# Second attention of an audio tower: score products read 32 rows of a strip in place of 17

## The chip, the cores and the metric

The program runs on one core of a Trainium2 chip. The metric is device time in microseconds (us), from the first to the last instruction and the little that lies around them; lower is better. TensorE (PE, with its weight loads as PEld) does the matrix products, VectorE (DVE), ScalarE (ACT) and GpSimd (POOL) the element work, SyncE (SP) issues most transfers. TensorE's clock is granted to it by the chip at one of two levels, 1.2 and 2.4 GHz; the profile tells the share granted, so 0.50 is 1.2 GHz throughout and 1.00 is 2.4 GHz throughout.

## What is computed

An input of 16 sequences of 375 frames and 128 channels goes through a convolution (371 frames are left) and four layers, each an attention and a feed-forward part. All of it is one program, stage after stage. The change lies in the attention of the second layer:

```python
H, dh = (NUM_HEAD, D // NUM_HEAD)        # 8 heads of 16
Q = x @ Wq.T + bq                        # K and V alike
Q = Q.reshape(B * H, L, dh)              # a flat reshape: rows of 16 numbers, 371 to a head
attn = jax.nn.softmax(jnp.einsum('bqd,bkd->bqk', Q, K) * scale, axis=-1)
context = jnp.einsum('bqk,bkd->bqd', attn, V)
out = context.reshape(B, L, D) @ Wo.T + bo
out = layernorm(out + x) * gamma + beta
```

## The kernel before

**Layout.** Heads are only 16 wide. Each head has a strip of 32 partitions of its own in the tiles `qT`, `kT` and `qmax`, four heads to a tile: head `g` of a half `b` begins at partition `32 * g`. Of a strip, 17 rows are in use (`FIELD = D1 + 1 = 17`): 16 numbers and one more row, which carries minus the row's largest score beside a 1 on the other side. The other 15 rows hold zeros: GpSimd clears the whole of the tile `qk` once at the stage's start, writes 17 columns of each head's 32 into it (lines 848 to 851), and TensorE transposes whole 128-column fields of it, zeros included, from where ScalarE copies them to `qT`, `kT` and `qmax`.

**Loops.** `attention1_stage` runs over 16 sequences, here called rows of the stage. A row has 12 steps (`STEPS`): four pairs of heads by three tiles of 128 positions (128, 128 and 115). In each step TensorE does

- `direct`: for the two heads of a pair, a product of `qT` (weights, 128 columns) with `kT` (371 columns) into two banks (line 958); VectorE then takes the largest of each row (line 1096, `at_qk<-psum`);
- `turned`: the same scores the other way round, nine steps later, with `kT` as weights and `qmax` (queries with minus the largest score in row 17) as the moving operand (line 978); ScalarE takes the exponential (line 1036);
- in steps 4 and 10, `weigh`: 12 products of the exponentials with `v`, over 128 (or 115) partitions, into strips of 32 output rows (line 991);
- small jobs through one bank: transposes of `qk` fields, of outputs and of `ctok` (line 908), the projections `proj0` to `proj2` (line 922) and the output product `y` (line 943).

Each product in float32 shows as two matmul records in the trace. Where `direct` has heads 0 and 1, `turned` has heads 2 and 3 in the same step (and the reverse), so the two together use all four strips of 32 rows of the array.

**Order.** All engines follow a fixed program order, held together by semaphores. In step 8 of a row stands `ctx`, the transposes of `ctok`: these wait until the context of an earlier row has been written to memory and read back in another shape. That chain of transfers begins with the projections: SyncE stores the projected tokens, waits, issues six loads of them in the flat shape (line 879), stores half of the context (line 900), waits for both halves, and only then loads `ctok` (lines 886, 888).

Of the kernel before, what the change touches and what calls it, by code (L numbers as in the profile page):

```python
# [737 lines left out]
FIELD = D1 + 1  # L738
# [4 lines left out]
def attention1_stage(nc, chip, dram, xn):  # L743

    with ExitStack() as ctx:
# [52 lines left out]
        def uses(i, kind, name):  # L798

            if kind == "mid":  # L800
                return len(MISC) * i - 1 + MISC.index(name)
            return sum(len(in_row(r, "edge")) for r in range(-1, i)) + in_row(i, kind).index(name)
# [5 lines left out]
        def group(hp):  # L808
            return hp // 2, [2 * (hp % 2), 2 * (hp % 2) + 1]

        def lagged(s):

            return (s - BEFORE) // QT % PAIRS, s % QT, 0 if s >= BEFORE else -1
# [90 lines left out]
        def _(pe):  # L904
# [41 lines left out]
            def direct(i, kind, par, s):  # L946

                hp, t = divmod(s, QT)
                b, groups = group(hp)
                if hp % 2 == 0 and t == 0:  # L950
                    pe.wait_ge(misc_kept, uses(i - 1, "edge" if isinstance(i, int) and i - 1 < 2 else "mid", f"k{b}") + 1)
                if kind == "mid" or STEPS * i + s - 2 - BEFORE >= 0:
                    pe.wait_ge(exp_done, STEPS * i + s - 2 - BEFORE + 1)
                elif s >= 3:
                    pe.wait_ge(max_done, s - 2)
                for e, g in enumerate(groups):
                    at = slice(32 * g, 32 * g + FIELD)
                    mm = nc.tensor.matmul(PAIR[2 * s % 3][:, e, 0:T], qT[at, par, b, t * P:(t + 1) * P],  # L958
                                          kT[at, par, b, 0:T])
                mm.then_inc(direct_done, 1)  # L960

            def turned(i, kind, par, s):

                hp, t, back = lagged(s)
                b, groups = group(hp)
                n = P if t < QT - 1 else LAST
                if s == BEFORE:
                    pe.wait_ge(misc_kept, uses(i, kind, "max0") + 1)
                if s == QT:
                    pe.wait_ge(misc_kept, uses(i, kind, "max1") + 1)  # L970
                if isinstance(i, int) and i == NB:
                    pe.wait_ge(max_done, STEPS * NB)
                    pe.wait_ge(exp_done, STEPS * i + s - 3 - BEFORE + 1)
                else:
                    pe.wait_ge(max_done, STEPS * i + s)
                for e, g in enumerate(groups):
                    at = slice(32 * g, 32 * g + FIELD)
                    mm = nc.tensor.matmul(PAIR[(2 * s + 1) % 3][0:n, e, 0:T],  # L978
                                          kT[at, par if back == 0 else 1 - par, b, t * P:t * P + n], qmax[at, b, 0:T])
                mm.then_inc(turned_done, 1)  # L980
# [14 lines left out]
            def row(i, kind, par):  # L995
                for s in range(STEPS):
                    for name in at_step(s)[:1]:
                        misc(i, kind, par, name)
                    if there(i, kind, 0):
                        direct(i, kind, par, s)  # L1000
                    if there(i, kind, lagged(s)[2]):
                        turned(i, kind, par, s)
                    if s == 4 and there(i, kind, -1):
                        weigh(i, kind, par, 0)
                    if s == 10 and there(i, kind, -1):
                        weigh(i, kind, par, 1)
                    for name in at_step(s)[1:]:
                        misc(i, kind, par, name)
# [2079 lines left out]
```

## Time and profile before

| | |
|---|---|
| median of 3 runs | 4902.63 us (4899.17 to 4907.45) |
| the profiled execution | 4898.67 us, its span 4896.9 us |
| mean granted TensorE clock over the span | 0.903 |
| PE busy | 4000.5 us (82%), 23175 matmul records |
| DVE, ACT, POOL busy | 56%, 46%, 23% |
| the stage of the change | from about 864 to 1445 us in the span |

Matmuls overlap, and their ends are modelled, so a busy PE is not a PE at its peak. "Idle before" and "waits" name what ended an engine's idle time. The granted clock is given for any stretch that is asked for.

### The profile page before, as it was taken

To read this page: it belongs to the slowest core of one execution; us is meant where nothing else is said; L and a number is where in the kernel's file an instruction comes from. 1 tells how busy PE (TensorE), PEld (TensorE's weight loads), DVE (VectorE), ACT (ScalarE), POOL (GpSimd) and SP (SyncE) were. 2 spreads that over 40 slices of the span, in tenths; PEclk is the share of its full clock that TensorE was granted. 3 is DMA by queue.
4 is the path that set the end of the run, shared out by engine and by line. 5 is a ranking of instruction groups with operands and counts; after the bars stand their busy time and mean duration, and the time that the engine had idled before them with its cause. 6 is when DMAs were issued, how large, how long until landed. Compare 5 with 4: busy or idle time off the path is not lost. (4 is left out here: it accounts for less than half of the span.)

```text
span 4896.9 us, 79258 instructions
## 1 busy us (share of the span) xinstructions
PE 4000.5 (82%) x23175; PEld 2477.9 (51%) x23175; DVE 2754.1 (56%) x8262; ACT 2243.4 (46%) x5399; POOL 1146.0 (23%) x1644
## 2 busy tenths in 40 slices
PE   7999995788885999889999999983277777488595
PEld 4555552333333555446666666651266666256353
DVE  0566665344433222446666666646399999265464
ACT  2565553233443333244454454533277777144242
POOL 0333330100002600612222222210411111400635
PEclk8999997687876999889999999996699999698797
DMA  3300000222210211210000000001111111100233
GB/s 111 130 0 0 0 0 0 50 52 50 56 26 16 82 35 35 68 49 1 1 1 1 1 1 1 1 11 34 42 49 49 48 48 45 44 1 1 82 87 91
DMA packets 258520, 171.58 MB, mean 35 GB/s; under 512 B 126529, under 2 KB 237555, under 8 KB 257139
## 3 DMA queue, kind: packets, MB, share of 16 engines
q1 hardware_dynamic: 221410, 113.04, 8.2%
q0 software_dynamic: 20736, 48.07, 3.3%
q10 hardware_dynamic: 16128, 7.35, 0.5%
q8 instruction: 137, 2.24, 0.2%
q14 instruction: 109, 0.89, 0.1%
HBM read 110.89 MB, written 73.71 MB: 38 GB/s over the span
## 5 line engine op out<-in xcount | busy, mean ns | idle before, releaser
L2625 ACT ACTIVATE spl_line<-spl_hn,spl_dicept,spl_dslope 128x128 f32<-128x128 f32 x1008 | 399.9, 480 | 89.3 <-ACT spl_y L2613 58.0
L2584 PE MATMUL psum<-spl_table,spl_part 128*128 128x128 f32 x3584 | 420.4, 276 | 0.0
L2584 PEld LDWEIGHTS psum<-spl_table,spl_part 128*128 128x128 f32 x3584 | 411.1, 193 | 0.2 <-issue 0.2
L2680 DVE SCALAR_TENSOR_TENSOR spl_part<-spl_hn,spl_line 128x128 f32<-128x128 f32 x1792 | 371.1, 283 | 0.1
L1803 PE MATMUL psum<-at_both 128*128 128x128 f32 (+2 forms) x1536 | 329.7, 358 | 0.2 <-DVE at_bent L1924 0.2
L1096 DVE TENSOR_REDUCE at_qk<-psum 128x2 f32<-128x742 f32 x192 | 178.5, 931 | 266.4 <-PE psum L958 265.3
L438 POOL TENSOR_SCALAR at_probs<-at_probs,at_inverse 128x371 f32<-128x371 f32 x384 | 218.9, 589 | 394.4 <-DVE at_inverse L594 394.4
L1947 POOL TENSOR_SCALAR at_probs<-at_probs,at_inverse 128x128 f32<-128x128 f32 (+2 forms) x384 | 193.9, 517 | 468.0 <-DVE at_inverse L1911 460.3
L1803 PEld LDWEIGHTS psum<-at_both 128*128 128x128 f32 x1536 | 246.0, 190 | 111.0 <-issue 56.1
L555 ACT ACTIVATE at_probs<-at_probs,at_negmax 128x371 f32<-128x371 f32 x384 | 228.8, 597 | 157.5 <-DVE at_negmax L583 157.5
L1840 ACT ACTIVATE at_both<-psum 128x256 f32<-128x256 f32 (+2 forms) x192 | 114.6, 597 | 403.1 <-DVE at_both L1889 403.1
L1465 PE MATMUL psum<-moe,ex_xT 128*128 x480 | 270.0, 645 | 0.6 <-DVE ex_lin L1554 0.3
L1567 DVE TENSOR_TENSOR ex_hid<-psum,ex_silu 128x512 f32<-128x512 f32 x120 | 83.0, 692 | 309.9 <-PE psum L1471 309.9
L605 DVE COPY at_probsT<-psum 128x768 f32<-128x768 f32 x192 | 183.9, 958 | 129.6 <-PE psum L498 128.5
L583 DVE CUSTOM_DVE_ANT_0 at_probs<-psum,w_shut 128x371 f32<-128x371 f32 x384 | 191.7, 537 | 95.7 <-PE psum L481 95.6
L1036 ACT ACTIVATE at_probsT<-psum 128x742 f32<-128x742 f32 (+1 forms) x192 | 151.1, 789 | 177.5 <-PE psum L978 177.3
L2542 POOL DMA_INDIRECT spl_table<-in_tile_rows,table_row x112 | 107.1, 956 | 532.1 <-ACT spl_y L2613 524.7
L1433 PEld LDWEIGHTS psum<-moe,ex_hT 128*128 128x128 f32 x1440 | 179.1, 191 | 95.8 <-issue 94.2
L1385 POOL DMA_INDIRECT part_x<-moe_xtok,moe_row x192 | 188.0, 979 | 146.8 <-POOLq L2864 88.9
L1433 PE MATMUL psum<-moe,ex_hT 128*128 x1440 | 213.9, 285 | 4.1 <-ACT ex_hT L1494 1.1
L1916 DVE COPY at_probsT<-psum 128x768 f32<-128x768 f32 (+2 forms) x192 | 131.4, 684 | 146.4 <-PE psum L1819 146.3
L2670 DVE TENSOR_SCALAR spl_line<-spl_hn,spl_dslope,spl_dicept 128x128 f32<-128x128 f32 x784 | 210.8, 356 | 4.2 <-ACT spl_hn L2606 3.8
(404 smaller groups left out, 8792.7 us busy)
## 6 DMA issues: line engine op xcount, KB each, us to landing
ex_xs<-part_x SPq DMA_DIRECT2D x240, 64.0 KB, 1.9
part_y<-ex_y SPq DMA_DIRECT2D x240, 64.0 KB
flat_qkv<-at_tok SPq DMA_DIRECT2D x48, 256.0 KB, 2.0
at_flat<-flat_qkv SPq DMA_DIRECT2D x96, 100.0 KB, 2.4
part_x<-in_zeros SPq DMA_DIRECT2D x17, 512.0 KB, 11.5
sorted_x<-in_zeros SPq DMA_DIRECT2D x14, 512.0 KB, 26.1
spl_xs<-sorted_x SPq DMA_DIRECT2D x112, 64.0 KB, 1.7
sorted_y<-spl_y ACTq DMA_DIRECT2D x112, 64.0 KB, 1.5
```

The source lines that it names most:

```text
L438: ins = nc.gpsimd.tensor_scalar(prow, prow, inverse[:, s % RING, e:e + 1], 1.0, ALU.mult, ALU.mult)
L555: nc.scalar.activation(prow, prow, ACT.Exp, scale=-1.0, bias=negmax[:, s % RING, e:e + 1], accum_out=rowsum[:, s % RING, e:e + 1]).then_in ...
L583: nc.vector.tensor_tensor_reduce(probs[:, s % RING, e, 0:T], S[s % 2][:, e, 0:T], chip.shut[:, 2 * P - t * P:2 * P - t * P + T], -1.0, 3e3 ...
L1385: nc.gpsimd.indirect_dma_start(chip.part_x[h], bass.IndirectOffsetOnAxis(ap=moe.row[:, j:j + 1], axis=0), moe.xtok[:, j // 2, :], None).th ...
L1433: mm = nc.tensor.matmul(Y[:, 0:P], hT[:, n % 2, f * P:(f + 1) * P], down, start=(f == 0), stop=(f == F - 1))
L1465: nc.tensor.matmul(A[n % 2][:, :], xT[:, n % 2, :], first).then_inc(gate_done, 1)
L1803: mm = nc.tensor.matmul(SU[:, e, 0:(j + 1) * P], both[:, q % 2, j, e, (u - j) * P:(u - j + 1) * P], both[:, q % 2, j, e, near(j):CH], star ...
L1947: ins = nc.gpsimd.tensor_scalar(prow, prow, inverse[:, r % RING, e:e + 1], 1.0, ALU.mult, ALU.mult)
L2584: mm = nc.tensor.matmul(Y[k % 2][:, 0:P], part[:, k % 2, g, :], table[:, k, P:2 * P], start=(at == 0), stop=(at == GRID - 1))
L2625: nc.scalar.activation(line[:, k % 2, g, :], hn[:, k % 2, :], ACT.Identity, scale=dslope[:, k % 2, g:g + 1], bias=dicept[:, k % 2, g:g + 1 ...
L2670: ins = nc.vector.tensor_scalar(line[:, j, g, :], hn[:, j, :], dslope[:, j, g:g + 1], dicept[:, j, g:g + 1], ALU.mult, ALU.add)
L2680: nc.vector.scalar_tensor_tensor(out=part[:, j, g, :], in0=hn[:, j, :], scalar=g / GRID, in1=line[:, j, g, :], op0=ALU.is_ge, op1=ALU.mult ...
```

## The change

Both kinds of score product read 32 rows of the strip, in place of 17. Weights and moving operand both gain 15 rows of zeros, so the sums are the same. Nothing else is edited; the instructions of every engine, their order, their waits and the place of each product in the array (a tile of 32 rows by 128 columns, at rows 0, 32, 64 or 96) stay as they were.

```diff
@@ direct
                 for e, g in enumerate(groups):
-                    at = slice(32 * g, 32 * g + FIELD)
+                    at = slice(32 * g, 32 * g + 32)
                     mm = nc.tensor.matmul(PAIR[2 * s % 3][:, e, 0:T], qT[at, par, b, t * P:(t + 1) * P],
                                           kT[at, par, b, 0:T])
@@ turned
                 for e, g in enumerate(groups):
-                    at = slice(32 * g, 32 * g + FIELD)
+                    at = slice(32 * g, 32 * g + 32)
                     mm = nc.tensor.matmul(PAIR[(2 * s + 1) % 3][0:n, e, 0:T],
                                           kT[at, par if back == 0 else 1 - par, b, t * P:t * P + n], qmax[at, b, 0:T])
```

## Rows read from the trace of the kernel before

The tables of stretches have these columns: the stretch, its length in us, then busy us and (x instructions) of PE, PEld, DVE, ACT and POOL, the granted clock, the DMA share and GB/s.

**Rows 1.** Busy time and clock, two stages.

```profile
147.00:751.00 604.00, 587.80 (x3391) 336.07 (x3390) 384.95 (x1143) 351.70 (x993) 222.53 (x394) 1.00 0.04 13
...
864.00:1445.00 581.00, 493.15 (x2859) 203.26 (x2859) 228.27 (x319) 214.22 (x335) 39.70 (x98) 0.76 0.21 49
```

**Rows 2.** Waits in 870 to 1440: in total, times, longest.

```profile
PE psum L908 <- DMA at_ctok<-flat_ctx: 45.3, 13, 4.5
```

**Rows 3.** Busy time and clock by stretch inside the stage.

```profile
884.00:931.00 47.00, 44.90 (x157) 18.06 (x157) 19.10 (x23) 9.74 (x16) 3.51 (x9) 0.50 0.22 60
932.00:938.00 6.00, 5.59 (x45) 2.62 (x37) 4.04 (x6) 3.17 (x5) 0.00 (x0) 1.00 0.18 19
938.00:945.00 7.00, 7.00 (x44) 2.47 (x43) 1.86 (x2) 2.76 (x5) 0.00 (x0) 0.56 0.00 0
...
962.80:1382.50 419.70, 354.04 (x2156) 146.26 (x2148) 172.30 (x241) 162.02 (x254) 28.26 (x72) 0.80 0.22 51
...
1314.30:1327.80 13.50, 11.13 (x51) 4.59 (x55) 3.41 (x4) 3.81 (x6) 0.00 (x0) 0.50 0.11 19
...
1396.20:1440.40 44.20, 42.76 (x273) 17.52 (x269) 15.36 (x23) 21.69 (x33) 0.55 (x1) 0.81 0.12 18
```

**Rows 4.** Stretches again, of line 991 alone: us, PE (x), PEld (x), PEclk.

```profile
884.00:925.00 41.00, 0.00 (x0) 0.00 (x0) 0.50 0.17 52
925.00:931.90 6.90, 3.94 (x24) 0.99 (x24) 0.50 0.49 102
932.00:938.50 6.50, 0.00 (x0) 0.00 (x0) 1.00 0.16 17
966.00:976.00 10.00, 0.00 (x0) 0.00 (x0) 0.50 0.10 11
976.00:979.70 3.70, 3.31 (x24) 0.98 (x24) 0.50 0.00 0
```

**Rows 5.** Timeline of PE at the first norm stage behind: start, us, line, tiles, records.

```profile
1484.24 5.69 PE L161 MATMUL psum<-hT,w_centre 128*128 128x512 f32 x8 [5.20 <-PEq L137]
```

**Rows 6.** Timeline of PE, 1315 to 1329 us, its clock at 0.50.

```profile
1315.77 0.90 PE L908 MATMUL psum<-w_ident,at_ctok 128*128 128x128 f32 x3 [3.33 <-DMA at_ctok<-flat_ctx]
...
1318.97 0.99 PE L958 MATMUL psum<-at_kT,at_qT 17*128 17x371 f32 x2
...
1320.77 1.65 PE L943 MATMUL psum<-at_ctxT,w_a_wo 128*128 128x384 f32 x2
1323.32 0.90 PE L908 MATMUL psum<-w_ident,at_qk 128*128 128x128 f32 x3 [0.90 <-DVE xnT L1078]
1324.15 0.99 PE L958 MATMUL psum<-at_kT,at_qT 17*128 17x371 f32 x2
...
1325.70 3.14 PE L991 MATMUL psum<-at_probsT,at_v 128*32 128x371 f32 x24
```

**Rows 7.** Timeline of PE, 1331 to 1343 us, its clock at 1.00.

```profile
1331.54 0.91 PE L922 MATMUL psum<-w_a_w,at_x 128*128 128x384 f32 x2 [0.92 <-ACT at_kT L1025]
1332.38 0.58 PE L958 MATMUL psum<-at_kT,at_qT 17*128 17x371 f32 x2
...
1333.22 0.55 PE L908 MATMUL psum<-w_ident,at_qk 128*128 128x128 f32 x3
1333.69 0.89 PE L958 MATMUL psum<-at_kT,at_qT 17*128 17x371 f32 x4
...
1340.39 2.08 PE L991 MATMUL psum<-at_probsT,at_v 128*32 128x371 f32 x24
```

**Rows 8.** Timeline of PE at the stage's start, clock at 0.50.

```profile
887.13 2.84 PE L958 MATMUL psum<-at_kT,at_qT 17*128 17x371 f32 x8
...
904.58 0.99 PE L978 MATMUL psum<-at_qmax,at_kT 17*128 17x371 f32 x2
```

**Rows 9.** Weight loads of 17 and of 32 rows: ns least, median, most.

```profile
L958 PEld LDWEIGHTS psum<-at_kT,at_qT x768: 181/184/333, 887.1 to 1422.0; 17*128 17x128 f32 x192
...
L2105 PEld LDWEIGHTS psum<-ret_qpar,ret_kT x768: 181/187/333, 4335.9 to 4469.3; 32*128 32x128 f32 x192
```

**Rows 10.** Timeline of PE in the fourth attention, clock at 0.50: products on 32-row strips.

```profile
4335.87 2.27 PE L2105 MATMUL psum<-ret_qpar,ret_kT 32*128 32x128 f32 x32
```

## The prediction

> **What bounds the kernel now.** Neither the number of products nor their shape in the array changes, so I looked first for what a row count could touch at all. I read the busy times and the granted clock by stretch, then the waits of the stage, then the PE timeline of one row. In the stage of the first attention PE is busy for 588 of 604 us and its clock stands at 1.00. In the stage of the change PE is busy for 493 of 581 us and its clock is only 0.76 [rows 1]. A clock that has only the levels 0.50 and 1.00 is low for 2 x (1 - 0.76) = 48% of the stage, some 280 us. The reader should look for what PE does in those stretches.
>
> From 884 to 931 us PE is busy for 44.9 of 47 us, and the clock is 0.50 throughout. From 932 it is 1.00; then it falls back in 938 to 945, though PE had been busy for 5.6 of the 6 us before [rows 3]. So idleness is not what holds it down. What differs is the kind of product. Up to 925 there is no product of line 991, which runs over 128 rows; there are only transposes, projections and the 17-row score products, up to four of them side by side. Then 24 records of line 991 run, and behind them the clock is up. In 932 to 938.5 there are none, and the clock falls. In the steady rows it is the same: low until line 991's 24 records from 976 on [rows 4]. Four strips of 17 rows fill 68 of the array's 128 rows. My reading is that the clock follows how much of the array is at work, rows included.
>
> **In a steady row** the order of events is this. PE waits for `ctok`, 13 times in the stage, 45.3 us in all [rows 2]; this wait is real idleness, and the clock falls in it. The row then goes on at 0.50 for about 13.5 us, until behind line 991 [rows 3, 6]. In 962.8 to 1382.5 the clock is 0.80, so 40% or 168 us are low [rows 3]; with the last phase behind 1382.5, like the one of 13.5 us shown, that is about 181 us in 13 phases. PE is the engine that the others wait for outside the `ctok` wait, so what it gains there the row gains.
>
> **The change itself** costs nothing that I can find. A load of 32 rows took 187 ns in the fourth attention beside 184 ns for 17 [rows 9]; loads overlap products. Products on 32-row strips overlap there as well: 32 of them in 2.27 us at the low clock [rows 10], where three transposes over 128 rows, of the same 128 columns, took 0.83 us [rows 6], so 32 in a row would take some 8.9 us. The added rows are in tiles that are written whole already, so no wait is added. I take 0 us; the bound is 3 ns for each of 1536 weight loads, 4.6 us if nothing hid them.
>
> **What the clock gives back.** Four strips of 32 rows are all 128 rows. At the low clock, work that fills 128 rows brought the clock back soon in the norm stage: its products of line 161 began at 1484.24, after a wait of 5.2 us, and eight of them lasted 5.69 us [rows 5]. I take it that `direct` and `turned` together now do the same.
>
> Prices at the two levels [rows 6, 7]. Low: three transposes 0.83 us (1323.32 to 1324.15), a pair of `direct` and `turned` 1.55 (to 1325.70), the product `y` and its wait 2.55 (1320.77 to 1323.32, 0.90 of it idle). High: transposes 0.47 (1333.22 to 1333.69), a pair 0.84 (1332.38 to 1333.22), a product of 384 columns 0.84 (1331.54 to 1332.38). Line 991's 24 records took 3.14 us where the clock was mostly low and 2.08 high.
>
> Behind the wait, transposes, a pair and transposes again run from 1315.77 to 1318.97, 3.20 us. I let these stay low. Then
> - the next pair, 1.80 us, becomes 1.80 x 0.84 / 1.55 = 0.98;
> - `y` with its wait, 2.55, becomes 0.84 + 0.90 = 1.74;
> - transposes and a pair, 2.38, become 1.31;
> - line 991's 3.14 become 2.08.
> Together 9.87 us become 6.11: 3.76 us a row, and 13 x 3.76 = 49 us. The phases average 181 / 13 = 13.9 us against 13.5 in the row priced; those 5 us more of low time give another 2 to 3. Sum 52 us. If one more pair has to stay low, a row gives 2.9 and the sum is 38; if nothing of a row were low, 3.76 + (3.20 - 1.78) = 5.2, and 70 with the same 3.
>
> The chain from the projections to `ctok` runs over SyncE and memory and doesn't get shorter. It starts behind PE's work in the row and PE waits for its end, and it lies in the part of the row that is already at 1.00. So the wait of about 3.3 us stays [rows 6], the clock still falls in it, and nothing of the gain is lost to it: the chain is late by the same amount in a shorter row.
>
> **Start of the stage.** `turned` begins at 904.58 [rows 8]; before that only two strips are used, and I expect no change. With four, I expect the clock up from about 908 in place of 932: 24 us of low work at a ratio of 0.84 / 1.55 = 0.54 for pure products, which I raise to 0.6 since VectorE's and ScalarE's turns don't shrink, give 9.6. The fall at 938 goes: 7 us x 0.4 = 2.8. Sum 12 us; bounds 5 (up only from 920) and 24 (all of 884 to 945 high: 54 us x 0.45).
>
> **End of the stage.** In 1396.2 to 1440.4 the clock is 0.81 with PE busy for 42.8 of 44.2 us [rows 3]: 16.8 us low. Times 0.4 that is 6.7; I take 5, since SyncE's stores set part of the end, and 0 and 7 as bounds.
>
> **Sum.** 52 + 12 + 5 = 69 us. Against the profiled span, 4896.9 - 69 = 4828; against the median of the runs, 4902.6 - 69 = 4834 us (the profiled execution, 4898.7, is 4 below it). With the bounds, 38 + 5 + 0 = 43 gives 4860, and 70 + 24 + 7 = 101 gives 4801.
>
> **Rivals.**
> *Nothing happens.* The clock may not look at rows, or rows of zeros may not count. Then every number of the stage stays, 4902.6 us. Against it: the low clock over 41 us of a busy PE without line 991 [rows 3, 4]. Two things speak for zeros counting: the transposes' moving operand is the identity, nearly all zeros, and line 991's `v` has 15 columns of zeros in 32; both are there in the stretches that bring the clock back, but neither is a whole row of zeros. The Trainium skill, "TensorE: Matmul & The Clock Gate", Part 1, says that the clock gate is set by how busy PE has been recently. By that sentence a busy PE is a fast one and the edit changes nothing, 4902.6; the trace of this stage disagrees, with 44.9 busy us of 47 at 0.50 [rows 3].
>
> *Only the plain places gain.* The 32-row products may be just short of enough in a steady row, because transposes, hand-overs and the `y` product with its idle 0.90 us lie between them [rows 6]. Then only the start, the end and some of the 13 rows gain: 12 + 5 and 0 to 5 rows of 3.76, so 17 to 36 us, about 4877.
>
> *Slower: the strips stop overlapping.* If a product with all 32 rows held up its neighbours, a step would cost more. With two strips in use, two steps of `direct`, 8 records, took 2.84 us at the low clock [rows 8]; with four, `direct` and `turned` of one step, also 8 records, take 1.55 [rows 6]. The difference is 1.3 us low and about 0.7 high, and with 192 steps at about 1.0 that is 190 us: 190 - 69 = 121 us slower, 5024. It decides from 69 / 192 = 0.36 us a step. Against it stand the 32-row products of the fourth attention, which do overlap [rows 10].
>
> **How the numbers follow.** I give the forecast 0.62, the partial gain 0.17, nothing 0.16, slower 0.05. A measurement of this kernel can tell about 0.2%, 10 us, from no change; both kinds of gain are beyond that: faster 0.79, same 0.16, slower 0.05. The range takes in the forecast with its bounds and the partial gain, 4801 to 4885, and leaves out the other two, 0.21.
>
> **What would show it.** The granted clock of the stage should rise from 0.76 to about 0.87, with some 5 us low a row in place of 13.5. The spacing of the `ctok` transposes, about 34 us now, should be about 31. More of the records of lines 958 and 978 should take what the first of a pair takes at 1.00, 0.58 us in place of 0.99 [rows 6, 7], and their shortest should stay. The clock should be up before the first product of line 991, near 908 us, and shouldn't fall at 938. The wait for `ctok` should stay at 13 times and some 45 us. I am wrong if the clock's rises still stand only behind line 991, and if the shortest 32-row product takes longer than the shortest 17-row one.

## The result, and the profile after

The changed kernel took 4867.56 us (median of 4 runs, 4864.33 to 4876.48), the kernel before 4905.04 us in the same comparison. The ratio is 0.9928, with a 95% interval of 0.9911 to 0.9945: 0.7% faster, some 37 us. Forecast were 69 us; the result lies in the stated range, but the forecast gain was nearly twice the measured one. The measured gain lies just above the partial gain (17 to 36 us), which had been given 0.17.

The profiled execution has a span of 4867.4 us. Stretches of it, with the columns of [rows 1]; the first is the stage, the others lie at its start:

```profile
864.00:1416.00 552.00, 460.27 (x2864) 194.09 (x2864) 228.09 (x319) 214.55 (x336) 38.05 (x96) 0.82 0.23 52
884.00:916.00 32.00, 30.55 (x102) 13.25 (x102) 14.25 (x17) 6.08 (x10) 2.84 (x7) 0.50 0.19 52
916.50:926.00 9.50, 9.09 (x71) 3.79 (x71) 5.81 (x9) 4.42 (x6) 0.24 (x1) 1.00 0.42 110
...
926.00:955.00 29.00, 25.62 (x191) 11.07 (x189) 15.67 (x22) 14.75 (x23) 3.50 (x10) 1.00 0.28 64
```

The last `y` of the stage ends at 1416.3 us, where it ended at 1453.0 before: some 37 us sooner. (The stretch of [rows 1] stops at 1445; taken to 1453 its clock is 0.76 too.) The stage's granted clock is 0.82, forecast was 0.87. The clock is up from about 916, where it was 932, and from there it stays up to 955: the fall of [rows 3] at 938 is gone. Line 991 alone, in the manner of [rows 4]:

```profile
884.00:916.30 32.30, 0.00 (x0) 0.00 (x0) 0.50 0.19 52
916.50:925.00 8.50, 2.08 (x24) 0.68 (x24) 1.00 0.36 101
```

All its 24 records now run at the high clock, so the clock came back before them, behind score products, transposes and projections alone. In the kernel before it never did that in this stage: each of its low stretches up to 1440 us ended behind records of line 991.

The wait for `ctok`, the row that answers to [rows 2]:

```profile
PE psum L908 <- DMA at_ctok<-flat_ctx: 51.8, 14, 7.0
```

As forecast, it did not shrink. Its fourteenth wait, the longest, is at the stage's end; the kernel before has it too, behind the stretch that [rows 2] covers; over 870 to 1453 us that kernel's row is:

```profile
PE psum L908 <- DMA at_ctok<-flat_ctx: 52.2, 14, 6.8
```

What a product costs did not change. The first line is of the kernel before, the second of the changed one (ns least, median, most):

```profile
L958 PE MATMUL psum<-at_kT,at_qT x768: 470/574/984, 887.1 to 1422.3; 17*128 17x371 f32 x192
```

```profile
L958 PE MATMUL psum<-at_kT,at_qT x768: 470/574/984, 885.5 to 1386.9; 32*128 32x371 f32 x192
```

Where the time came from is read from the first and the thirteenth transposes of `ctok` and the last `y`. In this order, first of the kernel before, then of the changed one:

```profile
966.46 0.90 PE L908 MATMUL psum<-w_ident,at_ctok 128*128 128x128 f32 x3 [3.23 <-DMA at_ctok<-flat_ctx]
...
1384.03 0.87 PE L908 MATMUL psum<-w_ident,at_ctok 128*128 128x128 f32 x3 [3.39 <-DMA at_ctok<-flat_ctx]
...
1451.35 1.65 PE L943 MATMUL psum<-at_ctxT,w_a_wo 128*128 128x384 f32 x2 [0.58 <-ACT at_ctxT L1025]
```

```profile
956.20 0.55 PE L908 MATMUL psum<-w_ident,at_ctok 128*128 128x128 f32 x3 [3.23 <-DMA at_ctok<-flat_ctx]
...
1351.25 0.87 PE L908 MATMUL psum<-w_ident,at_ctok 128*128 128x128 f32 x3 [3.18 <-DMA at_ctok<-flat_ctx]
...
1414.64 1.65 PE L943 MATMUL psum<-at_ctxT,w_a_wo 128*128 128x384 f32 x2 [0.58 <-ACT at_ctxT L1025]
```

The table is in us; its last line is the sum, and the gains are taken before rounding.

| | before | after | gain | forecast |
|---|---|---|---|---|
| first `ctok` transposes start at | 966.5 | 956.2 | 10.3 | 12 |
| from there to the thirteenth | 417.6 | 395.1 | 22.5 | 52 |
| from there to the end of the last `y` | 69.0 | 65.0 | 3.9 | 5 |
| | | | 36.7 | 69 |

Start and end came near what was forecast, the steady rows gave less than half. (The forecast of 52 us was for thirteen low phases. The thirteenth lies in the third line of the table and stayed as long as before; the larger part of the 3.9 us there stands where the clock of the kernel before fell once more, at 1403 us, which is gone.) The clock of the twelve spacings, before and after:

```profile
966.46:1384.03 417.57, 353.61 (x2149) 146.30 (x2149) 171.37 (x240) 160.95 (x252) 28.21 (x71) 0.79 0.23 51
```

```profile
956.20:1351.25 395.05, 331.60 (x2148) 139.59 (x2149) 171.34 (x240) 160.78 (x252) 28.23 (x71) 0.85 0.24 54
```

Reckoned as in the prediction, a row was at the low clock for some 14.6 us before and 9.9 us after, where the prediction expected some 5.

Behind the stage the profiled execution of the changed kernel took 7.2 us more than that of before, so the spans differ by 29.5 us only; the sixteen edited kernels of this document took 3443 to 3452 us there, the kernel before 3444, so this part has its own spread. The medians are 37.5 us apart.

**Two steady rows of the changed kernel.** The first three stretches are of one row. The wait for `ctok` lies in the first of them and its transposes begin at 1086.44; the clock falls behind the wait and is back after the second stretch:

```profile
1083.80:1087.00 3.20, 0.56 (x7) 0.40 (x7) 0.27 (x1) 0.19 (x1) 0.00 (x0) 1.00 0.20 59
1087.20:1090.40 3.20, 3.20 (x19) 1.32 (x15) 0.93 (x1) 1.58 (x3) 0.00 (x0) 0.50 0.30 30
1090.60:1094.00 3.40, 2.50 (x21) 1.04 (x21) 1.56 (x3) 1.28 (x2) 0.00 (x0) 1.00 0.00 0
...
1179.40:1182.70 3.30, 1.83 (x11) 1.00 (x11) 0.00 (x0) 0.49 (x1) 0.00 (x0) 0.50 0.36 70
1182.80:1186.10 3.30, 3.30 (x16) 1.50 (x13) 1.31 (x2) 1.36 (x3) 0.00 (x0) 0.50 0.09 9
1186.20:1189.50 3.30, 2.40 (x9) 0.93 (x12) 1.07 (x2) 0.72 (x2) 0.00 (x0) 0.50 0.00 0
1189.60:1192.90 3.30, 3.30 (x24) 0.96 (x24) 0.93 (x1) 1.04 (x2) 0.00 (x0) 0.50 0.00 0
```

The other four are a later row. The clock fell inside the wait, 1.6 us ahead of its end at 1180.87; transposes and 32-row products then ran for 5 us without a pause, and the clock did not come back until line 991's products, as in [rows 6]. The first row took 30.6 us, this one 34.2 (a row's time is taken from one transpose of `ctok` to the next). Of the twelve spacings, four were 31.1 us or shorter, and the last five were 34 us, like those of the kernel before.

### The profile page after: what moved, and what is told of

Same layout as the page of the kernel before. It is cut to its first block and busy times, and to the rows that moved or that the text cites. A ratio compares the mean times of both kernels' runs of the same rounds, so it can differ in the third digit from the quotient of the medians.

```text
span 4867.4 us, 79258 instructions
## 1 busy us (share of the span) xinstructions
PE 3968.7 (82%) x23175; PEld 2468.5 (51%) x23175; DVE 2752.9 (57%) x8262; ACT 2242.6 (46%) x5399; POOL 1147.2 (24%) x1644
```

## The experiments

Theory A is the prediction's: the clock follows how much of the array is at work, rows included, whatever they hold. The first four runs ask whether rows are the cause at all.

**The changed kernel again, and each half of the change alone.** The edit of the halves:

```diff
 direct:  at = slice(32 * g, 32 * g + 32)      # turned keeps FIELD = 17
 turned:  at = slice(32 * g, 32 * g + 32)      # direct keeps FIELD = 17
```

> The changed kernel once more, for its spread and for how many rows of the stage take some 30.6 us in place of 34. Theory A (the clock follows how much of the array is at work, rows included, and in a steady row the 32-row products are just at the edge): 4858 to 4880 us again, the clock up before the first product of line 991 at the stage's start, no fall near 938; rows of 30.6 and of 34 us both occur, their number another than 5 or 6 by chance. Rival B (rows don't count, the gain was chance): about 4900, every rise of the clock behind line 991.

Measured: 4866.6 us, ratio 0.9925 (0.9911 to 0.9938). Its rows took 35.7, 33.6, 34.2, 31.1, 30.6, 30.6, 33.4, 34.3, 31.1, 33.2, 34.1 and 34.3 us: again four short ones, at other places. The clock was up at 905, before line 991. A's numbers hold; B, that the gain was chance, falls.

> Only the direct products read 32 rows, the turned ones 17. Theory A: 98 of the 128 rows at work where both run, so less than with all; the fall near 938 may go, steady rows stay at 34 us: 4888 to 4900, a gain of 5 to 15 us. Rival B: as before, about 4903. Rival C (one of the two kinds alone brings the gain, by its time and not by the clock): the whole 37 us here or in the run with turned alone.

> Only the turned products read 32 rows. Theory A: the same as with direct alone within 5 us, 4888 to 4900, since both have the same number of records. Rival B: about 4903. Rival C: the whole gain here or there.

Measured: 4890.3 us with `direct` alone (ratio 0.9972, 0.9961 to 0.9983) and 4889.6 with `turned` alone (0.9967, 0.9955 to 0.9979). Either half gains some 15 us, as A said, the two together 38. The two halves' gains add up to 31; by the times alone, the difference to 38 is not clear of the intervals. The traces tell more. The stretches of `direct` alone:

```profile
884.00:931.00 47.00, 44.87 (x157) 18.05 (x157) 19.09 (x23) 9.75 (x16) 3.51 (x9) 0.50 0.22 60
932.00:938.00 6.00, 5.59 (x41) 2.56 (x33) 4.04 (x6) 3.08 (x5) 0.00 (x0) 0.99 0.18 19
938.00:945.00 7.00, 6.64 (x58) 2.82 (x57) 2.66 (x3) 4.47 (x9) 0.55 (x1) 1.00 0.00 0
...
960.00:1320.00 360.00, 302.87 (x1868) 125.94 (x1862) 147.07 (x205) 139.86 (x221) 24.57 (x62) 0.79 0.22 50
```

Up to 931 it shows the same busy times and the same 157 records as the kernel before, and the steady rows are at 0.79; but the fall at 938 is gone, and in the run with `turned` alone too. So with 98 rows at work (two strips of 32 and two of 17) the clock stayed up at that place, and neither half ever brought it back before line 991; the two together did. The 15 us of `direct` alone are 3 at the start, 7 in the first rows of the steady part and 4 at the end. Rival C falls: the gain is no matter of one kind of product.

**24 rows in both.**

```diff
-                    at = slice(32 * g, 32 * g + FIELD)
+                    at = slice(32 * g, 32 * g + 24)
```

> Both kinds of score product read 24 rows (17 and 7 of zeros). Theory A: 96 of 128 rows are at work, by another way nearly the 98 of the runs in which only one kind reads 32; so the same time as those, 4885 to 4895, steady rows of 34 us, no fall near 938. Rival I (a strip counts only when it is full, or by kind of product): 4903 as before, or 4867 as with 32.

Measured: 4890.0 us, ratio 0.9973 (0.9962 to 0.9985). 96 rows by another way give what 98 gave, and in the trace too the fall at 938 is gone while every return of the clock stands behind records of line 991. A strip doesn't have to be full to count for something, and the kind of product doesn't matter; Rival I falls.

**Ones in the spare rows of the keys.**

```diff
+            nc.gpsimd.memset(qk[:, :, :, :, 1, :, FIELD:], 1.0).then_inc(pads, 1)
```

> All 32 rows are read, and the 15 spare rows of every key hold ones in place of zeros (those of the queries stay zero, so the scores are the same). Theory A: rows count whatever they hold, 4858 to 4880, like the changed kernel. Rival D (what counts is operands that aren't zero, and zeros count less): the clock is up sooner in steady rows, all 13 take about 30.6 us, 4835 to 4850.

Measured: 4876.0 us, ratio 0.9940 (0.9926 to 0.9954). D asked for a faster kernel, and it is not faster: one short row (32.1 us) and then rows of 34 to 35. D falls, and the zeros count as rows, as far as this shows: the ones stand on one side only, opposite zeros, and spare rows with numbers on both sides were not run. Whether the 9 us to the changed kernel are chance in how the rows fall or something that the ones do isn't settled; the intervals just overlap.

**Is it `y` that spoils the steady rows?** `y` moves from step 9 to step 10, behind line 991, once with 32 rows and once with 17.

```diff
-                   "y": 9, "k0": 10, "q1": 11, "k1": 11}
+                   "k0": 10, "y": 10, "q1": 11, "k1": 11}
```

> The changed kernel, and the output product y stands behind line 991 in step 10, in place of step 9: between the wait for ctok and line 991 there are now only transposes and 32-row score products, without y and its idle 0.9 us. Theory A2 (steady rows fell back to 34 us because y and its idle time lie in the low stretch): all 13 rows take 30.5 to 32 us, low for some 3 to 7 us each; about 4840 us. Rival E (the steady rows are too thin for another reason, the wait's place against the clock's turns): rows of 31 and of 34 us still occur, 4860 to 4875.

> The kernel before with the same move of y, score products over 17 rows. Theory A2: without full rows the clock still comes back only behind line 991; rows shorten only by what line 991 comes sooner (2.55 us at the low clock, so 1 to 1.5 us a row): 4885 to 4900. Rival F (the move itself, not the rows, brings the gain): as fast as the version with 32 rows.

Measured: 4867.2 us with 32 rows (ratio 0.9911, 0.9895 to 0.9928) and 4909.2 with 17 (1.0005, 0.9995 to 1.0016). My theory A2 misses: rows took 30.9 to 34.6 us, only two under 31.5, and the median is that of the changed kernel. The version with 17 rows did not gain the 1 us a row either, so Rival F (the move itself) falls. Rival E stays, without saying what the cause is.

**Taking away the wait for `ctok`.** The transposes of `ctok` go to the end of step 9, the next row's `q0` and `k0` in front of them:

```diff
-  "max0": 7, "ctx": 8, "q0": 9, "y": 9, "k0": 10, "q1": 11, "k1": 11}
+  "max0": 7, "q0": 8, "k0": 9, "ctx": 9, "q1": 10, "y": 10, "k1": 11}
```

> The changed kernel, and the transposes of ctok stand at the end of step 9 in place of step 8, with the next row's q0 and k0 in front of them, so that the wait for ctok (3.3 us a row) is covered. Theory A: without the wait the clock doesn't fall in a steady row, rows take 26 to 28 us: 13 x 7 = 90 us less than before on top of the start's and end's 16, about 4800. Rival G (the clock falls for another reason than this wait): only the wait's 13 x 3 us go, about 4830.

> The kernel before with the same move of the ctok transposes, score products over 17 rows. Theory A: 17-row products let the clock fall even without a wait, as near 938 us in the kernel before; so rows still have a low part, and the gain is the wait's 3 us a row plus a part: 4840 to 4865. Rival H (rows don't matter once the wait is gone): within 5 us of the version with 32 rows.

> The order with the ctok transposes in step 9 (4781 us with 32 rows, 4819 with 17), here with 24 rows. Theory A: in between, 4785 to 4812. Rival I: at one of the two ends.

Measured: 4780.9 us with 32 rows (ratio 0.9738, 0.9722 to 0.9754), 4793.3 with 24 (0.9777, 0.9761 to 0.9793), 4819.1 with 17 (0.9816, 0.9800 to 0.9833). The wait in the 32-row version, and 960 to 1320 us in the versions with 32, 24 and 17 rows, in this order:

```profile
PE psum L908 <- DMA at_ctok<-flat_ctx: 10.0, 6, 6.8
```

```profile
960.00:1320.00 360.00, 331.17 (x2427) 147.11 (x2423) 187.71 (x266) 182.03 (x285) 28.76 (x72) 1.00 0.28 62
```

```profile
960.00:1320.00 360.00, 334.76 (x2387) 147.26 (x2382) 187.24 (x261) 178.52 (x281) 28.84 (x72) 0.96 0.27 61
```

```profile
960.00:1320.00 360.00, 335.11 (x2342) 146.45 (x2344) 185.80 (x261) 175.13 (x276) 30.09 (x76) 0.94 0.28 63
```

The wait falls to 10.0 us in 6 times; counted with the last wait of the stage, as here, the kernel before has 52.2 in 14. Rows take 26.0 to 27.5 us with 32 rows, and the clock fell once in these 360 us, for some 3 us at 1038. The order by row count is clean: 1.00, 0.96, 0.94 in clock, and 4781, 4793, 4819 in time; the 24 rows came as expected. For 32 and 17 rows A's expectations were too timid, by 20 us each. With 17 rows, too, seven of the twelve rows pass without a fall and take 26 to 27 us; the difference lies in the other five, where the clock falls and comes back only behind line 991. Between 17 and 32 rows 38 us remain (in the two traces, 11 at the start, 11 in the twelve rows, the rest behind them), so Rival H (only the wait matters) falls, and G with it. This version beats both kernels, by 2.6% against the one before; its edit is a row of step numbers.

**Taking away the idleness, not the wait.** In front of the wait, products that nobody needs, over 128 rows:

```diff
                 elif name == "ctx":
+                    for _ in range(4):
+                        nc.tensor.matmul(M[:, 0:3 * P], chip.centre[:, :],
+                                         chip.a1_w[:, :, :, :].rearrange("p s k d -> p (s k d)"))
                     pe.wait_ge(ctx_in, 32 * (i - 1))
```

> The changed kernel, with four needless products of 384 columns over 128 rows in front of the wait for ctok (some 2.6 us of its 3.3 at the high clock), whose output is written over. It takes away the idleness of PE, not the wait. Theory A: the clock doesn't fall in the wait, and 32-row products hold it; rows take 29 to 30 us with the wait as long as before: 4815 to 4835. Rival G (the fall has another cause than idleness): no change or slower, 4867 to 4900.

> The kernel before with the same filling products, score products over 17 rows. Theory A: the clock often holds through the wait, but 17-row products let it fall elsewhere in the row: 4830 to 4880, and 10 to 50 us slower than with 32 rows. Rival H (only idleness matters, rows don't): within 5 us of the version with 32 rows.

Measured: 4822.1 us with 32 rows (ratio 0.9837, 0.9818 to 0.9856), 4876.4 with 17 (0.9948, 0.9932 to 0.9965). The PE timeline of the first (the added lines move the numbers behind them by three), then 960 to 1320 us of each; the last two lines are the stretch before a fall and a low stretch with 17 rows:

```profile
1098.93 2.85 PE L940 MATMUL psum<-w_a_w,w_centre 128*128 128x384 f32 x8
1102.12 0.55 PE L908 MATMUL psum<-w_ident,at_ctok 128*128 128x128 f32 x3 [0.34 <-DMA at_ctok<-flat_ctx]
```

```profile
960.00:1320.00 360.00, 331.46 (x2301) 145.58 (x2301) 174.12 (x243) 163.28 (x258) 28.88 (x72) 1.00 0.26 60
```

```profile
960.00:1320.00 360.00, 332.19 (x2083) 141.12 (x2083) 159.83 (x225) 149.39 (x235) 27.77 (x70) 0.91 0.25 56
...
1102.20:1105.60 3.40, 2.65 (x21) 1.23 (x20) 0.93 (x1) 1.43 (x3) 0.00 (x0) 1.00 0.31 39
...
1105.60:1115.70 10.10, 9.20 (x43) 3.00 (x41) 2.48 (x3) 2.30 (x4) 0.00 (x0) 0.50 0.01 1
```

With 32 rows the clock never falls in the steady rows, and all take 29.2 to 30.3 us with `ctok` no sooner than before; Rival G (another cause than idleness) falls. With 17 rows it falls at 1105.6, though the filling products had left only 0.75 us of waiting, in front of the `ctok` transposes at 1103.19; it comes back behind line 991, 10.1 us later. In the first six rows with 17 it falls so behind waits of 0.38 to 1.47 us, while with 32 rows waits of 2.40 and 1.37 us went by without a fall. But it doesn't fall always: in four of the twelve rows with 17 the clock stays up throughout, and they take 29.4 to 29.7 us like those with 32. The rows are worth 54 us between 17 and 32 with the same filling (forecast 10 to 50; in the two traces 12 at the start and 32 in the twelve rows), and Rival H falls. If the order of the small jobs costs nothing by itself, the two runs also split the gain of the covered wait: 4822 to 4781 us, 41 us, is the wait's own time.

**Less filling.** As a loop of 1 or 2 in place of 4. What was open: why most of the rows fell back.

> The changed kernel with one filling product of 384 columns in front of the wait for ctok in place of four. In the changed kernel's trace a row takes 30.6 us where the clock falls 0.5 to 0.8 us behind the wait's end, and some 34 us where it falls 1.2 us or more ahead of it. Theory J (that place decides): with some 0.7 us less idle time in front, the fall comes later against the wait's end or not at all, more rows take 29 to 31 us, 4835 to 4862. Rival K (rows drift back to 34 us for a cause behind the wait): at least half of the rows at 34, 4862 to 4875.

> The same with two filling products. Theory J: no row of 34 us is left or one or two, 4820 to 4845. Rival K: rows of 34 us remain, 4855 or more.

> The kernel before (17 rows) with two filling products. Theory A: the clock falls in the wait or behind it and comes back only behind line 991, rows of 33 to 35 us, 4885 to 4905, at least 40 us slower than with 32 rows. Rival H (only idleness matters): within 5 us of the version with 32 rows.

Measured: 4866.1 us (0.9922, 0.9906 to 0.9939) with one, 4840.8 (0.9873, 0.9856 to 0.9889) with two, 4884.9 (0.9969, 0.9957 to 0.9980) with two and 17 rows. Two stretches of the version with two filling products and 32 rows:

```profile
1113.00:1125.00 12.00, 11.10 (x59) 4.42 (x59) 3.42 (x4) 3.73 (x6) 0.00 (x0) 0.57 0.08 8
1023.00:1113.00 90.00, 77.54 (x550) 33.48 (x550) 42.86 (x60) 39.97 (x63) 7.18 (x18) 1.00 0.26 60
```

With one filling product, three of the twelve spacings had no fall and took 29.6 to 29.9 us; the nine others took 33.4 to 35.7. With two, seven are 30.1 us or less, and the time is the one that J gave (4820 to 4845), but five rows of 33 to 35 us are left where J had one or two. And where the clock did fall, it stayed low for some 10 us or more and came back behind line 991, also where the fall came 0.5 to 1.8 us behind the wait's end; in three rows of the changed kernel falls at 0.5 to 0.8 us had lasted some 3 us only. J's ground was thin already: in the changed kernel, falls 0.46 and 0.93 us behind the wait lasted some 10 us, and the row of 31.1 us had its fall 2.5 us ahead of the wait's end. So theory J, that the fall's place against the wait's end decides, does not hold as put: one filling product gave nothing over none, which is K's number. What the two show is that the rows which gain are those in which the clock doesn't fall. With 17 rows and two filling products 44 us are missing; H falls again.

## Why the prediction was half right

**Cause: right.** The clock at 0.50 under a busy PE was read correctly as a matter of rows at work. 17 rows, 24 rows, 32 in one kind of product and 32 in both give 4902 to 4907, 4890, 4890 and 4867 us. At the stage's start the traces part without an exception: in all eight kernels whose score products both read 32 rows the clock was up at 905 to 916 us, before any product of line 991; in the nine with fewer rows, the kernel before among them, it came up at 929 us or later, behind at least 24 records of that line. The rule of the Trainium skill that was set against it ("TensorE: Matmul & The Clock Gate", Part 1: how busy PE has been) would have given no change; PE was busy 44.9 of 47 us at 0.50 before, and the edit, which adds no busy time, brought the clock back at 916.

**Cost of the added rows: right, 0 us.** 470, 574 and 984 ns before and after; rows in which the clock stayed low as long as before took 34.0 to 34.2 us, before 34.1 to 34.5. So the slower rival did not occur.

**Start and end: right.** 10.3 of 12 us and 3.9 of 5. The clock was up at 916 and, in the repeated run, at 905; forecast was 908. The 4 us at the end are there with 32 rows in one kind of product alone, and with 24 rows, too.

**Zeros count: right** as far as the ones show.

**The step that failed** is the one introduced with "I let these stay low. Then": the clock was to come back 3.2 us behind the wait in each of 13 rows, for 3.76 us a row and 52 us. Where it did, the price was right, and a row took 30.6 us against 34.2. But it did in four of twelve spacings, and in others for a part, so the term was worth 22.5 us. The support for it was one place in the norm stage [rows 5], whose products are all of 128 rows and of one kind; that score products with their transposes and hand-overs fill the array less is a likely reason, but no run shows it. In the row at 1180.87, 5 us of them did not bring the clock back. The prediction named this as the second rival, "just short of enough in a steady row", and priced it at 17 to 36 us; by the evidence at hand it should have had more than 0.17. The lower bound of the forecast's sum, 38 us for the steady rows, was no bound, since it assumed a return in every row too.

**What I took for one thing is two.** A clock that stays up and one that comes back are told apart by these runs. With 98 rows in use it stayed up at 938 and came back nowhere before line 991. With 32-row strips it stayed up through the 360 us with four filling products, and but for one short fall with the wait covered, and came back before line 991 in some rows only. With 17 rows it never came back in a steady row without records of line 991, yet it stayed up through four of twelve rows with filling and seven of twelve with the wait covered. The prediction's evidence from 932 to 945 was about staying up and was used for coming back.

**Left open.** What makes the difference between a row that regains the clock after one short stretch and one that doesn't. `y` alone is not it, and neither is the place of the fall. Whether it is the rows alone or all of the array's cells in use that count is open too, since every edit changed rows only. That rows of 34 us repeat themselves once they have set in, five times in a row at the end of the changed kernel's stage, is seen and not explained.

## What to carry to other kernels

Look at the granted clock under the busy share: here a PE that was busy for 95% of a stretch at 0.50 was doing products that used few rows, and rows of zeros that lay there anyway cost nothing to include. Better still, find what lets the clock fall: here a wait of 3.3 us for one transfer, in each row, cost its own time and as much again in clock, and reordering small jobs in front of it gave 88 us with 17 rows (4907 to 4819), more than twice what the wider products gave. Price a clock's return only from stretches of the same work, not from denser ones.

## What the runs showed of the hardware that I had not expected

- Rows of zeros, in weights and moving operand alike, count for the clock: 4905 to 4867 us with the same sums. They cost no time, 574 ns in the median with 17 and with 32 rows.
- Useless products can pay: 2.85 us of them in a wait of 3.3 us took a row from 34 to 29.4 us, 4867 to 4822 us in all.
- Neither half of the edit brought the clock back before line 991, both together did; in time, 15 and 16 us apart and 38 together, which is not clear of the sum.
